# Attention: in each block of scores, the first-pass scores of the pair five ahead are put in front of the second-pass scores

## The chip, the core and the metric

The kernel runs as one launch on one core of a Trainium2 chip. The core's engines (TensorE for matrix products, VectorE, ScalarE, GpSimd, and SyncE for transfers) each work through a list of their own in order and wait for each other by semaphores. The metric is the device time of one run in microseconds (us). In the rows PE is TensorE, PEld its loading of weights, DVE VectorE, ACT ScalarE and POOL GpSimd.

## What is computed

Four layers are computed for 8 sequences (batches) of 256 tokens with 128 features. The change touches only the four multi-head attentions, each of 16 heads of size 8. The first one reads:

```python
q = jnp.einsum('bse,hde->bhsd', x, Wq) + bq[None, :, None, :]
k = jnp.einsum('bse,hde->bhsd', x, Wk) + bk[None, :, None, :]
v = jnp.einsum('bse,hde->bhsd', x, Wv) + bv[None, :, None, :]
scores = jnp.einsum('bhsd,bhtd->bhst', q, k) / jnp.sqrt(jnp.asarray(D, x.dtype))
w = jax.nn.softmax(scores, axis=-1)
o = jnp.einsum('bhst,bhtd->bhsd', w, v)
...
return o @ Wo.T + bo
```

Attention 1 adds a causal mask; attention 2 turns q and k by fixed angles first; attention 3 has no biases.

## The kernel before

The program is a row of stages with a fence of all engines after each. The four attentions are stages of their own (`attention_pe`, `attention_dve`, `attention_act`, `attention_pool`, each called with a = 0 to 3), so that whatever an attention takes longer, the program takes longer.

Within an attention, the work is cut into 8 batches b, and a batch into 8 pairs of heads p. Every pair is scored twice. The **first pass**, `S1(b, p)` (L542), computes scores with queries on the partitions; VectorE takes each row's maximum from them (`red`, L728; in the causal attention two pieces, L725 and L726). Two pairs' maxima are put among the queries' columns (`maxima`, L736 and L738), TensorE transposes these (`T2`, L561) and ScalarE copies the result out (`q2`, L821). The **second pass**, `S2(b, p)` (L574), then computes the scores with keys on the partitions, the maximum already taken off, and ScalarE takes the exponential (`ex`, L832). TensorE multiplies with V (`AV`, L602); L840 copies the sums out, `TR` (L613) transposes them, VectorE divides (L745, L749), `OT` (L621) transposes back, L850 or L848 copies, `project_out` (L628) applies the output weights and VectorE adds the result (L760). For the batches ahead stand in the same lists: `project_qk_pe` (L409), which is copied out by L430 or L427; the split into bfloat16 pieces on GpSimd (L452 to L476); `T` (L524), which transposes half a batch, copied half by VectorE (L718) and half by ScalarE (L814); `project_v_pe` (L415).

S1, S2 and T write to a **ring** of three slots, of two PSUM banks each. Which slot a use takes is its place in the list that `ring_order` gives, modulo three, and `slot_free` makes it wait for the reader of the use three places before it: for `red` where that was an S1, for `ex` where it was an S2, for both copies where it was a T.

The first-pass scores run `LEAD = 5` pairs ahead. TensorE's list, written out by hand, has eight **blocks** a batch, `scores(b, k)`: in block k stand S2(b, k) and S1 of pair k + 5 (of the next batch from k = 3 on). Below, S1(8) to S1(12) are the next batch's pairs 0 to 4. Between the blocks stand, in order: T2(1) and AV of the last batch's pairs 6 and 7 behind block 0; T and TR behind 1; T2(2) and OT behind 2; L409 and L628 behind 3; T2(3) and AV(0, 1) behind 4; T and AV(2, 3) behind 5; T2 of the next batch and TR behind 6; L415 and AV(4, 5) behind 7. Batches 6 and 7 have no L409, and in the last batch S1 ends with block 2.

Of the kernel before, what the change touches and what calls it, by code (L numbers as in the profile page):

```python
# [56 lines left out]
def build(nc, packs, x_in, out, sorted_in, sorted_out, stop=99):  # L57
    with ExitStack() as ctx:
# [122 lines left out]
        def ring_order():  # L181
            order = [("T", 0, 0), ("T", 0, 1)] + [("S1", 0, p) for p in range(LEAD)]
            for b in range(BATCH):
                for k in range(PAIRS):
                    order.append(("S2", b, k))
                    b1, p1 = divmod(PAIRS * b + k + LEAD, PAIRS)
                    if b1 < BATCH:
                        order.append(("S1", b1, p1))
                    if k in (1, 5) and b + 1 < BATCH:
                        order.append(("T", b + 1, k // 4))  # L190
            return order

        LEAD = 5
        RING = ring_order()
        RING_AT = {use: i for i, use in enumerate(RING)}

        def slot_of(kind, b, i):
            return 2 * (RING_AT[kind, b, i] % 3)
# [204 lines left out]
        def head_rows(h):  # L403
            return slice(SLOT * h, SLOT * h + SLOT)


        def project_qk_pe(pe, a, b):
            for t in range(TPB):
                ins = nc.tensor.matmul(bank7[:, t * SEQ:(t + 1) * SEQ], xT[:, (2 * b + t) * P:(2 * b + t + 1) * P],  # L409
                                       ATT[a]["w"][:, 0:2 * P], start=True, stop=True)  # L410
            ins.then_inc(proj_done, 1)
# [85 lines left out]
        def attention_pe(pe, a):  # L497
# [3 lines left out]
            def slot_free(kind, b, i):  # L501
                at = RING_AT[kind, b, i]
                if at < 3:
                    return
                was, b0, i0 = RING[at - 3]
                if was == "T":
                    pe.wait_ge(tev_dve, 2 * (8 * a + b0) + i0 + 1)
                    pe.wait_ge(tev_act, 2 * (8 * a + b0) + i0 + 1)
                elif was == "S1":
                    pe.wait_ge(red_done, 8 * (8 * a + b0) + i0 + 1)  # L510
                else:
                    pe.wait_ge(exp_done, 8 * (8 * a + b0) + i0 + 1)
# [16 lines left out]
            def S1(b, p):  # L529

                B = 8 * a + b
                slot_free("S1", b, p)
                s = slot_of("S1", b, p)
                if p % 4 == 0:
                    pe.wait_ge(tev_dve, 2 * B + 1 + p // 4)
                if p % 4 == 2:
                    pe.wait_ge(tev_act, 2 * B + 1 + p // 4)
                for t in range(TPB):
                    keys = (t + 1) * P if causal else SEQ
                    at = t * P if causal else t * SEQ  # L540
                    for h in range(2):
                        ins = nc.tensor.matmul(ring[:, s + h, at:at + keys],  # L542
                                               qkT[b % 2][head_rows(h), p, 0, t * P:(t + 1) * P],
                                               qkT[b % 2][head_rows(h), p, 1, 0:keys], start=(t == 0),
                                               stop=not causal, skip_group_check=True)
                if causal:
                    for t in range(TPB):
                        for h in range(2):
                            ins = nc.tensor.matmul(ring[:, s + h, 2 * t * P:(2 * t + 1) * P], identb[:, :],
                                                   maskb[:, t, t * P:(t + 1) * P], start=False, stop=(t == 1),  # L550
                                                   skip_group_check=True)
                ins.then_inc(s1_done, 1)
# [12 lines left out]
            def S2(b, p):  # L565

                B = 8 * a + b
                slot_free("S2", b, p)
                s = slot_of("S2", b, p)
                pe.wait_ge(q2_evac, 4 * B + p // 2 + 1)  # L570
                for t in range(TPB):
                    from_q = t * P if causal else 0
                    for h in range(2):
                        ins = nc.tensor.matmul(ring[:, s + h, t * SEQ:(t + 1) * SEQ - from_q],  # L574
                                               qkT[b % 2][head_rows(h), p, 1, t * P:(t + 1) * P],
                                               q2T[head_rows(h), p // 2 % 2, p % 2, from_q:SEQ],
                                               start=(t == 0), stop=not causal, skip_group_check=True)
                if causal:
                    for t in range(TPB):
                        for h in range(2):  # L580
                            ins = nc.tensor.matmul(ring[:, s + h, t * SEQ:t * SEQ + P], identb[:, :],
                                                   maskTb[:, t, t * P:(t + 1) * P], start=False, stop=(t == 1),
                                                   skip_group_check=True)
                ins.then_inc(s2_done, 1)
# [46 lines left out]

            def scores(b, k):

                S2(b, k)
                b1, p1 = divmod(PAIRS * b + k + LEAD, PAIRS)
                if b1 < BATCH:
                    S1(b1, p1)

            project_qk_pe(pe, a, 0)
            project_v_pe(pe, a, 0, bank6)  # L640
# [9 lines left out]
            for b in range(BATCH):  # L650
                B = 8 * a + b
                more = b + 1 < BATCH
                scores(b, 0)
                if b:
                    pe.wait_ge(v_evac, B + 1)
# [3 lines left out]
                if b:  # L659
                    AV(b - 1, 6)  # L660
                    AV(b - 1, 7)
                scores(b, 1)
                if more:
                    T(b + 1, 0)
                if b:
                    TR(b - 1, 1)
                scores(b, 2)
                pe.wait_ge(q2_evac, 4 * B + 2)
                T2(b, 2)
# [1167 lines left out]
        @block.tensor  # L1837
        def _(pe):
            c = new_counts()
            for n, phase in enumerate(PHASES):  # L1840
                arrivals(pe, phase, n)
                if phase[0] == "norm":
                    norm_pe(pe, c, phase[2])
                elif phase[0] == "attention":
                    attention_pe(pe, phase[1])
                elif phase[0] == "experts":
                    router_pe(pe, c, phase[1])
                    if phase[1] == 1:
                        experts_pe(pe, phase[1])
                    else:  # L1850
                        sorted_pe(pe, phase[1])
                elif phase[0] == "top":
                    top_pe(pe, c)
                elif phase[0] == "relative":
                    rel_pe(pe)
                elif phase[0] == "fold":
                    fold_pe(pe, c)
                fence(pe, c)
# [196 lines left out]
```

## Time and profile before

| | |
|---|---|
| three runs | 1357.02, 1356.3, 1355.65 us; median 1356.3 |
| the profiled execution | 1351.15 us, of which the span from first to last instruction is 1349.3 |
| granted TensorE clock, mean over the span | 0.865 of full speed |
| busy, share of the span | TensorE 1055.8 us (78%), VectorE 801.1 (59%), ScalarE 626.2 (46%), GpSimd 313.1 (23%) |
| first T to last L628, attentions 0, 1, 2, 3 | 35.93 to 175.57, 299.82 to 452.81, 917.25 to 1056.90, 1080.88 to 1220.36 |

The shares are means over stages with different limits, so what bounds an attention is read from its own stretch. A row of the timeline gives the start, the length, the engine, the line of the code, the tiles written and read, and how many instructions were put together; in brackets stands how long the engine had been idle and on what.

### The profile page before, as it was taken

To read this page: it belongs to the slowest core of one execution; us is meant where nothing else is said; L and a number is where in the kernel's file an instruction comes from. 1 tells how busy PE (TensorE), PEld (TensorE's weight loads), DVE (VectorE), ACT (ScalarE), POOL (GpSimd) and SP (SyncE) were. 2 spreads that over 40 slices of the span, in tenths; PEclk is the share of its full clock that TensorE was granted. 3 is DMA by queue.
4 is the path that set the end of the run, shared out by engine and by line. 5 is a ranking of instruction groups with operands and counts; after the bars stand their busy time and mean duration, and the time that the engine had idled before them with its cause. 6 is when DMAs were issued, how large, how long until landed. Compare 5 with 4: busy or idle time off the path is not lost. (4 is left out here: it accounts for less than half of the span.)

```text
span 1349.3 us, 26099 instructions
## 1 busy us (share of the span) xinstructions
PE 1055.8 (78%) x9450; PEld 738.7 (55%) x9450; DVE 801.1 (59%) x1911; ACT 626.2 (46%) x975; POOL 313.1 (23%) x521
## 2 busy tenths in 40 slices
PE   1899957529999689999579868967999589994290
PEld 1556536426666456666447757754665356653290
DVE  5799734457676454444452454457998489975151
ACT  1688822316666422222201524435888468882130
POOL 2444224442331000000000000005442133310534
PEclk9799967869999799999755989977999779996595
DMA  8000002230000000000300000000000000000122
GB/s 334 1 2 2 1 15 78 70 143 1 2 2 2 1 1 0 0 0 0 145 0 0 1 0 0 0 1 1 2 1 2 1 1 2 1 2 0 51 63 70
DMA packets 24465, 33.85 MB, mean 25 GB/s; under 512 B 2864, under 2 KB 22064, under 8 KB 23856
## 3 DMA queue, kind: packets, MB, share of 16 engines
q1 hardware_dynamic: 14832, 24.92, 5.1%
q0 software_dynamic: 2048, 4.20, 1.0%
q10 hardware_dynamic: 7488, 3.41, 0.9%
q8 instruction: 64, 1.05, 0.3%
q14 instruction: 33, 0.27, 0.1%
HBM read 24.07 MB, written 8.45 MB: 24 GB/s over the span
## 5 line engine op out<-in xcount | busy, mean ns | idle before, releaser
L832 ACT ACTIVATE work<-ring 128x1024 f32<-128x1024 f32 (+1 forms) x256 | 249.2, 973 | 78.4 <-PE ring L574 49.1
L728 DVE TENSOR_REDUCE mrow<-ring 128x4 f32<-128x1024 f32 x192 | 233.6, 1219 | 35.1 <-PE ring L542 35.1
L602 PE MATMUL bank<-work,Vaug 128*32 128x256 f32 (+1 forms) x2048 | 132.1, 371 | 1.9 <-DVE work L749 1.5
L1092 PE MATMUL ring<-xT,region_b 128*128 x256 | 122.6, 605 | 0.0
L455 POOL CAST Z<-work 128x512 bf16<-128x512 f32 (+1 forms) x120 | 80.3, 669 | 142.0 <-DVE work L430 71.0
L1128 ACT ACTIVATE work<-ring 128x512 f32<-128x512 f32 x64 | 38.1, 597 | 126.2 <-PE ring L1092 126.2
L1154 DVE TENSOR_TENSOR work<-work,ring 128x512 f32<-128x512 f32 x64 | 43.9, 688 | 87.8 <-ACT work L1128 87.5
L524 PE MATMUL ring<-identb,Z 128*128 128x128 bf16 x1024 | 76.5, 236 | 17.9 <-DVE Z L452 17.6
L1106 PEld LDWEIGHTS ring<-region_b,work 128*128 128x128 f32 x512 | 67.4, 194 | 37.6 <-issue 34.8
L821 ACT ACTIVATE work<-bank 128x512 bf16<-128x512 bf16 x128 | 76.4, 597 | 15.0 <-PE bank L561 14.6
L524 PEld LDWEIGHTS ring<-identb,Z 128*128 128x128 bf16 x1024 | 66.3, 106 | 29.5 <-DVE Z L452 19.5
L602 PEld LDWEIGHTS bank<-work,Vaug 128*32 128x32 f32 x2048 | 64.2, 109 | 32.2 <-issue 3.6
L1106 PE MATMUL ring<-region_b,work 128*128 128x128 f32 x512 | 69.0, 278 | 7.4 <-DVE work L1154 7.4
L1749 POOL COPY xg<-xn 128x256 f32<-128x256 f32 x8 | 3.1, 400 | 305.4 <-DVEq L279 247.7
L383 PE MATMUL ring<-common,xn 128*128 128x128 f32 x64 | 14.3, 417 | 75.9 <-ACT xn L359 75.9
L1092 PEld LDWEIGHTS ring<-xT,region_b 128*128 128x128 f32 x256 | 45.3, 196 | 34.1 <-issue 34.1
L458 POOL MEMSET Z<- 128x64 bf16 x28 | 4.6, 166 | 238.1 <-PE bank L561 238.1
L542 PE MATMUL ring<-qkT 64*128 64x256 bf16 (+1 forms) x512 | 52.5, 292 | 6.0 <-DVE qkT L718 5.4
L561 PE MATMUL bank<-identb,Z 128*128 128x128 bf16 x512 | 52.2, 226 | 4.1 <-DVE Z L738 2.1
L383 PEld LDWEIGHTS ring<-common,xn 128*128 128x128 f32 x64 | 13.0, 226 | 76.4 <-issue 76.4
L574 PE MATMUL ring<-work,qkT 64*128 64x256 bf16 (+1 forms) x512 | 50.6, 277 | 2.6 <-DVE mrow L728 1.2
L814 ACT ACTIVATE qkT<-ring 128x1024 bf16<-128x1024 bf16 x32 | 32.8, 1024 | 38.8 <-PE ring L524 38.8
(298 smaller groups left out, 2213.8 us busy)
## 6 DMA issues: line engine op xcount, KB each, us to landing
region_b<-in_pack SPq DMA_DIRECT2D x1, 4747.5 KB, 14.8
region_a<-in_pack SPq DMA_DIRECT2D x1, 4242.0 KB, 13.3
region_a<-in_pack SPq DMA_DIRECT2D x1, 3669.0 KB, 14.3
region_b<-in_pack SPq DMA_DIRECT2D x1, 3332.5 KB, 22.4
work<-sorted_in SPq DMA_DIRECT2D x52, 64.0 KB, 1.8
sorted_out<-work ACTq DMA_DIRECT2D x52, 64.0 KB, 1.6
sorted_in<-z SPq DMA_DIRECT2D x1, 1024.0 KB, 16.8
out<-x SPq DMA_DIRECT2D x1, 1024.0 KB, 5.1
```

The lines of the kernel that those rows point to most:

```text
L455: return g.tensor_copy(dst, src.unsqueeze(2).to_broadcast([P, R, count, HD]))
L524: ins = nc.tensor.transpose(ringb[:, s + p // 2, at:at + P], Zb[b % 2][:, w, t, 8 * h + 2 * p:8 * h + 2 * p + 2, :], identb[:, :])
L542: ins = nc.tensor.matmul(ring[:, s + h, at:at + keys], qkT[b % 2][head_rows(h), p, 0, t * P:(t + 1) * P], qkT[b % 2][head_rows(h), p, 1, 0 ...
L561: ins = nc.tensor.transpose(bank7b[:, at:at + P], Zb[b % 2][:, 0, t, 2 * p:2 * p + 2, :], identb[:, :])
L574: ins = nc.tensor.matmul(ring[:, s + h, t * SEQ:(t + 1) * SEQ - from_q], qkT[b % 2][head_rows(h), p, 1, t * P:(t + 1) * P], q2T[head_rows( ...
L602: ins = nc.tensor.matmul(bank6[32 * j:32 * j + 32, g * SEQ + from_q:(g + 1) * SEQ], Vaug[:, b % 2, t, 32 * head:32 * head + 32], PT[:, PT_ ...
L728: g.tensor_reduce(mrow[:, p, :], ring[:, s:s + 2, :].rearrange("p h (t n) -> p (h t) n", t=2), AX_X, ALU.max).then_inc(red_done, 1)
L821: g.activation(q2T[:, j % 2, :, :], bank7b[:, 0:512].rearrange("p (a n) -> p a n", a=2), ACT.Copy).then_inc(q2_evac, 1)
L832: g.activation(PT[:, PT_SLOT[p], :].rearrange("p (h n) -> p h n", h=2)[:, :, 0:width], ring[:, s:s + 2, 0:width], ACT.Exp, scale=SC).then_ ...
L1092: ins = nc.tensor.matmul(ring[:, 2 * (k % 2) + part, :], w1[:, e * F + part * f * P + fc * P:e * F + part * f * P + fc * P + P], rows, sta ...
L1106: ins = nc.tensor.matmul(ring[:, 4 + e % 2, t * P:(t + 1) * P], hb[:, k % HR, t * P:(t + 1) * P], w2[:, (e * f + fc) * P:(e * f + fc + 1) ...
L1154: g.tensor_tensor(hb[:, k % HR, :], sg[:, k % HR, :], ring[:, 2 * (k % 2), :], ALU.mult).then_inc(h_ready, 1)
```

## The change

In `ring_order` and in `scores(b, k)` the two members of a block change places: S1 of the pair five ahead is issued first, and S2 behind it. Since the ring's list is turned with it, both also take other slots and wait for other readers.

```diff
@@ ring_order
             for b in range(BATCH):
                 for k in range(PAIRS):
-                    order.append(("S2", b, k))
                     b1, p1 = divmod(PAIRS * b + k + LEAD, PAIRS)
                     if b1 < BATCH:
                         order.append(("S1", b1, p1))
+                    order.append(("S2", b, k))
                     if k in (1, 5) and b + 1 < BATCH:
                         order.append(("T", b + 1, k // 4))
@@ attention_pe
             def scores(b, k):
 
-                S2(b, k)
                 b1, p1 = divmod(PAIRS * b + k + LEAD, PAIRS)
                 if b1 < BATCH:
                     S1(b1, p1)
+                S2(b, k)
```

At the start of attention 0, TensorE's list has before, from S1(4) on (L542 is S1, L574 is S2, L561 is T2, L524 is T):

```order
L542 MATMUL ring<-qkT 128x256 x4
L574 MATMUL ring<-work,qkT 128x256 x4
L542 MATMUL ring<-qkT 128x256 x4
L561 MATMUL bank<-identb,Z 128x128 x4
L574 MATMUL ring<-work,qkT 128x256 x4
L542 MATMUL ring<-qkT 128x256 x4
L524 MATMUL ring<-identb,Z 128x128 x16
```

The same stretch of TensorE's list now:

```order
L542 MATMUL ring<-qkT 128x256 x8
L574 MATMUL ring<-work,qkT 128x256 x4
L561 MATMUL bank<-identb,Z 128x128 x4
L542 MATMUL ring<-qkT 128x256 x4
L574 MATMUL ring<-work,qkT 128x256 x4
L524 MATMUL ring<-identb,Z 128x128 x16
```

S1(5) has moved in front of S2(0), S1(6) in front of S2(1), and T, which stood behind S1(6), now stands behind S2(1).

Block 3 of batch 0 and the L409 behind it, on TensorE before, with the semaphores that a row waits for (`red_done` is VectorE's reduction, `exp_done` the exponential, `tev_dve` and `tev_act` the two copies of T, `q2_evac` L821):

```order
L574 MATMUL ring<-work,qkT 128x256 [waits q2_evac,tev_act,tev_dve]
L574 MATMUL ring<-work,qkT 128x256 x3
L542 MATMUL ring<-shared 128x256 [waits tev_dve,exp_done]
L542 MATMUL ring<-shared 128x256 x3
L409 MATMUL bank<-region_a,xT 128x256 [waits q2_evac]
```

The same block now:

```order
L542 MATMUL ring<-shared 128x256 [waits tev_dve,tev_act]
L542 MATMUL ring<-shared 128x256 x3
L574 MATMUL ring<-work,qkT 128x256 [waits q2_evac,red_done]
L574 MATMUL ring<-work,qkT 128x256 x3
L409 MATMUL bank<-region_a,xT 128x256 [waits q2_evac]
```

S1(8) now waits for T's copies in S2(3)'s stead, and S2(3) waits for a reduction, that of S1(7). The lists of VectorE and ScalarE are the same before and now.

## Rows read from the trace of the kernel before

**Rows 1.** Stretches, one batch each of attentions 0 and 1: busy times, granted clock.

```profile
78.88:95.00 16.12, 15.75 (x203) 9.80 (x200) 14.62 (x25) 13.48 (x18) 7.10 (x14) 1.00 0.01 2
381.35:399.85 18.50, 18.50 (x267) 12.67 (x264) 13.12 (x33) 12.44 (x18) 6.53 (x12) 1.00 0.01 2
```

**Rows 2.** Timeline, TensorE, attention 0, batch 2: start, length, line, tiles.

```profile
80.77 0.39 PE L574 MATMUL ring<-work,qkT 64*128 64x256 bf16 x4
...
81.00 0.38 PE L542 MATMUL ring<-qkT 64*128 64x256 bf16 x4
...
81.31 1.07 PE L524 MATMUL ring<-identb,Z 128*128 128x128 bf16 x16
...
84.90 1.13 PE L409 MATMUL bank<-region_a,xT 128*128 128x256 f32 x4
...
87.50 1.10 PE L602 MATMUL bank<-work,Vaug 128*32 128x256 f32 x16
...
91.09 0.39 PE L574 MATMUL ring<-work,qkT 64*128 64x256 bf16 x4
...
93.33 0.71 PE L415 MATMUL bank<-region_a,xT 128*128 128x128 f32 x4
```

**Rows 3.** Timeline, VectorE, the same batch.

```profile
81.42 1.23 DVE L728 TENSOR_REDUCE mrow<-ring 128x4 f32<-128x1024 f32 x1 [0.21 <-PE ring L542]
...
82.56 0.68 DVE L718 COPY shared<-ring 128x1024 bf16<-128x1024 bf16 x1
...
83.65 1.21 DVE L728 TENSOR_REDUCE mrow<-ring 128x4 f32<-128x1024 f32 x1
...
86.34 0.68 DVE L430 TENSOR_TENSOR work<-bank,region_a 128x512 f32<-128x512 f32 x1
```

**Rows 4.** Timeline, ScalarE, the same batch.

```profile
91.77 1.02 ACT L832 ACTIVATE work<-ring 128x1024 f32<-128x1024 f32 x1
```

**Rows 5.** Line 738 in this batch: shortest, median, longest in ns; starts.

```profile
L738 DVE TENSOR_TENSOR Z<-mrow,Z x4: 197/384/697, 81.0 to 93.6; 128x8 bf16<-128x8 f32 x4
```

**Rows 6.** Timeline, GpSimd, the same batch.

```profile
93.56 0.67 POOL L476 TENSOR_TENSOR work<-work,Z 128x256 f32<-128x256 f32 x1
```

**Rows 7.** Timeline, TensorE, start of attention 0.

```profile
45.81 0.60 PE L542 MATMUL ring<-qkT 64*128 64x256 bf16 x4 [0.18 <-DVE mrow L728]
...
48.51 1.89 PE L524 MATMUL ring<-identb,Z 128*128 128x128 bf16 x16
...
52.91 1.13 PE L409 MATMUL bank<-region_a,xT 128*128 128x256 f32 x4
```

**Rows 8.** Timeline, VectorE, start of attention 0.

```profile
46.10 2.35 DVE L728 TENSOR_REDUCE mrow<-ring 128x4 f32<-128x1024 f32 x2
...
54.18 0.69 DVE L430 TENSOR_TENSOR work<-bank,region_a 128x512 f32<-128x512 f32 x1
```

**Rows 9.** Timeline, ScalarE, last batch of attention 0.

```profile
162.65 1.02 ACT L832 ACTIVATE work<-ring 128x1024 f32<-128x1024 f32 x1 [0.16 <-PE ring L574]
```

**Rows 10.** Timeline, VectorE, start of attention 1.

```profile
310.88 0.68 DVE L726 TENSOR_REDUCE mrow<-ring 128x2 f32<-128x512 f32 x1
```

**Rows 11.** Timeline, TensorE, start of attention 1.

```profile
311.79 1.06 PE L524 MATMUL ring<-identb,Z 128*128 128x128 bf16 x16
```

**Rows 12.** Timeline, TensorE, attention 1, batch 4.

```profile
386.12 0.34 PE L574 MATMUL ring<-work,qkT 64*128 64x256 bf16 x4
...
386.72 0.34 PE L542 MATMUL ring<-qkT 64*128 64x128 bf16 x4
...
388.87 1.08 PE L409 MATMUL bank<-region_b,xT 128*128 128x256 f32 x4
```

**Rows 13.** Timeline, ScalarE, attention 1, batch 4.

```profile
387.65 0.60 ACT L821 ACTIVATE work<-bank 128x512 bf16<-128x512 bf16 x1
```

**Rows 14.** Timeline, ScalarE, attention 1, last batch.

```profile
441.90 0.38 ACT L848 ACTIVATE work<-bank 128x256 f32<-128x256 f32 x1
```

**Rows 15.** Timeline, TensorE, attention 1, last batch.

```profile
442.33 0.71 PE L628 MATMUL bank<-region_b,work 128*128 128x128 f32 x4
```

## The prediction

> **What bounds the kernel now.** I first asked for the busy times of one steady batch in an attention without a mask and in the causal one [rows 1]. In the causal batch TensorE is busy 18.50 of 18.50 us: there only TensorE's own work counts. In the other (attention 0; attentions 2 and 3 look the same) it is busy 15.75 of 16.12, at full granted clock, VectorE 14.62 and ScalarE 13.48. So TensorE bounds both; the mask-free batch also holds short waits, and the change can only exchange these. I then read each engine's timeline through that batch to see which wait ends last at each place [rows 2 to 4], and the first and last batches, where the engines are not yet, or no longer, in step [rows 7 to 15].
>
> **What changes in the waits.** A use waits for the reader of the use three places back. Before, S2(k) mostly waited for the reduction of S1(k+3), issued two blocks earlier, and S1(k+5) for the exponential of S2(k-1), one block earlier. Now S2(k) waits for the reduction of S1(k+4), one block earlier, and S1(k+5) for the exponential of S2(k-2), two blocks earlier. The reduction, 1.23 us long, gets the short rope, and the exponential, 1.02, the long one [rows 3, 4]. No instruction is added or removed; S1 and S2 have the same shape, so TensorE's work stays. Besides, S1 comes about 0.23 earlier within a block and S2 0.23 later (80.77 to 81.00); in the causal attention, where four mask products follow each, 0.60 (386.12 to 386.72) [rows 2, 12].
>
> **A steady mask-free batch.** Take batch 2 with block 1 starting at 80.77 as before. S1(6) now stands there and S2(1) at 81.00; the reduction can start 0.42 behind its S1 (81.00 to 81.42), thus at 81.19. T stays at 81.31 and ends at 82.38 [rows 2, 3]. VectorE's copy of T starts then, at about 82.41 instead of 82.56, and the chain behind it (copy, two small steps, then the reduction of S1(7)) keeps its 1.09 (82.56 to 83.65): that reduction starts at 83.50 and ends at 84.71 [rows 3]. Now S2(3) waits for it and starts at 84.76. L409 follows a score product by 0.31 (as 81.00 to 81.31), so at 85.07 instead of 84.90: 0.17 late. But what matters of L409 is L430 on VectorE, and the adding and AV behind it. L430 needs 1.27 from L409's start (52.91 to 54.18, where TensorE had it waiting) [rows 7, 8], so it starts at 86.34. Before, VectorE itself started it only at that same 86.34, because the reduction of S1(8) was in front; that one is now earlier. AV(0, 1) thus stays at 87.50, and the loss is given back [rows 2, 3].
>
> In the second half, S2(6) was at 91.09; S1(11) takes its place, S2(6) stands at 91.32 and can be read by ScalarE 0.42 later, at 91.74. Its exponential started at 91.77 before, behind ScalarE's own copy of AV's bank, so it starts there still, and L821 behind it still releases L415 at 93.33 [rows 2, 4]. S2(7) waits for the reduction of S1(11) until 91.09 + 0.42 + 1.23 = 92.74, which that same wait of L415 hides. The batch comes out at 16.12 as before. I take 0 with bounds of -0.1 and +0.1 a batch, since at three places two chains meet within less than that; some six steady batches in each of three attentions make this -1.8 to +1.8.
>
> **The start of a mask-free attention.** Here the engines begin empty and VectorE's reductions run back to back (two in 2.35 from 46.10) [rows 8]. Before, S2(1) waited for the first of these two (S1(4)'s, over at about 47.3) and S1(6) came right behind it. Now S1(6) takes that place, and S2(1) waits for the second (S1(5)'s): 46.10 + 2.35 + 0.05 = 48.50. T follows by about 0.55 (a score product takes 0.60 here [rows 7]): 49.05 instead of 48.51. The 16 transposes, the exponentials and L409 all queue behind, and nothing waits in front of them that could absorb it: **+0.55**. Lower bound 0.2, if TensorE's queue makes up part; upper 0.8.
>
> **The end of a mask-free attention.** In the last two batches there is no L409 or L430 to hide S2's delay: what decides is L628, behind the copy of OT, which on ScalarE stands behind S2(2)'s exponential. That exponential waited 0.16 for its scores already [rows 9], so up to 0.23 passes on; batch 6 returns some of it, since its adding no longer stands behind a late reduction. Between 0 and 0.23, I take +0.1. Together 0.55 + 0.1 = 0.65, for three attentions **1.95**.
>
> **The causal attention.** At its start S2(1) again waits for the reduction of S1(5), over at 310.88 + 0.68 = 311.56 [rows 10]; S2(1) at 311.61 and its products and mask, about 0.5, put T at 312.11 instead of 311.79 [rows 11]: **+0.32**. In a steady block S2(2) stands 0.60 later, so its exponential and L821 too: L821 then ends at 387.65 + 0.60 + 0.60 = 388.85 and releases L409 at 388.91, against 388.87 before [rows 12, 13]: +0.04, six times **0.24**. In the last batch the copy in front of L628 started at 441.90 and ended 0.05 before L628 [rows 14, 15]: 0.60 late, it makes L628 0.60 late. The batch before has the same pattern with some slack (no L409): between 0 and 0.60, I take 0.3. Sum 0.32 + 0.24 + **0.9** = 1.46.
>
> **Sum.** 1.95 + 1.46 = 3.4 us on the profiled execution's 1351.15 (its span of 1349.3 and 1.85 around it, which the change leaves alone): 1354.55 there. The median of the runs shown is 5.15 above that execution, so I set the same 3.4 on it: **1359.7**. The terms' own bounds give some 1357.3 to 1363. What a measurement can tell from no change is 0.2%, 2.7 us; the forecast lies a little beyond it.
>
> **Rivals.** *Absorbed (no change).* The starts cost less than I read, since the same waits reappear as shorter ones a few blocks on, and only the causal end is left: about +1, 1357.3. For it: in the steady batch a loss of 0.17 vanished in just that way. Against: at the starts VectorE has no idle time in front of the deciding reduction.
>
> *VectorE meets GpSimd more often (slower).* L738, 128x8 elements, takes 0.20 at its shortest and 0.70 at its longest, in the last of its four places in a batch [rows 5], where it starts with a GpSimd instruction (93.56 + 0.67 = 94.23) and ends behind it (93.58 + 0.70 = 94.28) [rows 5, 6]. Behind it stands the reduction of S1(12), for which S2(0) of the next batch now waits. S2(0) is due about when that reduction, shifted as above, ends, so any second blocked instruction (up to 0.50 more) would come through in full. At half of that, 0.25 in each of 18 batches, 4.5 more: 1364.2. It decides from about 0.15 a batch, where it would be as large as the start's loss. Against: moved 0.2 earlier, L738 meets the tail of another GpSimd instruction rather than the whole of this one, which would help.
> The Trainium skill, page "SBUF — State Buffer", section "SBUF: two separate sides", says that VectorE and GpSimd share a pair of SBUF ports as an exclusive lock, held for a whole instruction, and that the loser is fully blocked. By that rule the price hangs on which GpSimd instruction is met, up to the rival's sum; the trace agrees, with the 0.05 between the two ends.
>
> *VectorE paces the loop (faster).* If reductions were what everything waits for, getting S1 0.23 earlier would shorten each of 18 batches by 0.23, 4.1 us, and at the starts, too, nothing would be lost but the causal attention's 1.46: 1353.6 or a little under. It decides from 0.23 a batch. For it: VectorE is the second busiest, and L430 was late because of a reduction. Against: 1.5 us of a batch VectorE is idle, 0.21 of it right before the reduction at 81.42, on TensorE [rows 1, 3].
>
> That the change doesn't do what it says is no case: in the lists the two have changed places on TensorE and nothing else has.
>
> **How the numbers follow.** My forecast 0.45, absorbed 0.25, GpSimd 0.18, VectorE pacing 0.12. A quarter of my forecast's own spread lies under 2.7 us: 0.11 of its 0.45. Slower by over 0.2%: 0.34 + 0.18 = 0.52. Within: 0.11 + 0.25 and 0.02 of the pacing case, 0.38. Faster: 0.10. The range runs from 1353, just under the pacing case, to 1366, past the GpSimd case.
>
> **What would show it.** Right: S2(3) waits for VectorE's L728 in every mask-free batch by some 0.5, its batches stay within 0.1 of 16.12, waits of S1 for the exponential are gone, T in batch 0 stands 0.5 later against the first T, and in the causal attention L628 of the last batch 0.6 later. Wrong: a batch other than 16.12 by 0.2 or more (S2(0) waiting for L728 would point to GpSimd; VectorE without idle time and a shorter batch to pacing), or starts that show no delay.

## The result, and the profile after

| | before | after |
|---|---|---|
| median of 5 runs each | 1356.3 us (1352.52 to 1358.42) | 1363.9 us (1359.41 to 1366.88) |
| ratio, 95% interval | | 1.0058 [1.003, 1.0086] |
| profiled execution | 1351.15, span 1349.3, mean granted clock 0.865 | 1363.9, span 1362.1, clock 0.859 |

The change makes the kernel slower by about 7.6 us (0.58%; the interval allows 4.1 to 11.7); it was forecast to by 3.4. The first question is where the two traces part. For that I cut each span into the four attentions (first T to last L628, as in the table of before) and the stretches between them. The first column of runs, "before again", is a control described below: the kernel before, profiled once more.

| us | before | before again | after | after again |
|---|---|---|---|---|
| attention 0, no mask | 139.64 | 139.64 | 140.63 | 140.62 |
| attention 1, causal | 152.99 | 152.97 | 154.19 | 154.19 |
| attention 2, no mask | 139.65 | 139.63 | 140.64 | 140.62 |
| attention 3, no mask | 139.48 | 139.45 | 140.46 | 140.45 |
| the four together | 571.76 | 571.69 | 575.92 | 575.88 |
| stages outside them | 777.54 | 778.81 | 786.18 | 785.32 |
| of these, between attentions 1 and 2 | 464.44 | 461.87 | 466.83 | 466.81 |
| and behind attention 3 | 128.94 | 129.56 | 132.45 | 131.58 |

An attention's length repeats to 0.03 us from one profile to the next. The four together cost +4.1 to +4.2, near the 3.4 forecast. The stages outside, whose instructions the change doesn't touch, are longer by 6.5 to 8.6, and the forecast had nothing for them. (The stretches ahead of attentions 0 and 1 differ, too, but before again has them about as long as after.)

**The steady batch.** This is TensorE in attention 0, batch 2, of the kernel after: start, length, line, tiles, and in brackets the idle time before it with what ended it. Everything is 2.26 later than in [rows 2], since the attention starts 1.72 later and has lost its start's 0.53 by then.

```profile
83.03 0.39 PE L542 MATMUL ring<-qkT 64*128 64x256 bf16 x4
83.26 0.38 PE L574 MATMUL ring<-work,qkT 64*128 64x256 bf16 x4
83.58 1.07 PE L524 MATMUL ring<-identb,Z 128*128 128x128 bf16 x16
...
86.29 0.39 PE L542 MATMUL ring<-shared 64*128 64x256 bf16 x4
87.05 0.39 PE L574 MATMUL ring<-work,qkT 64*128 64x256 bf16 x4 [0.37 <-DVE mrow L728]
87.37 1.13 PE L409 MATMUL bank<-region_a,xT 128*128 128x256 f32 x4
...
89.78 1.09 PE L602 MATMUL bank<-work,Vaug 128*32 128x256 f32 x16
...
93.37 0.39 PE L542 MATMUL ring<-shared 64*128 64x256 bf16 x4
...
95.61 0.71 PE L415 MATMUL bank<-region_a,xT 128*128 128x128 f32 x4
```

VectorE in the same batch, to read beside [rows 3]:

```profile
85.78 1.21 DVE L728 TENSOR_REDUCE mrow<-ring 128x4 f32<-128x1024 f32 x1
...
88.61 0.69 DVE L430 TENSOR_TENSOR work<-bank,region_a 128x512 f32<-128x512 f32 x1
...
91.02 0.64 DVE L738 TENSOR_TENSOR Z<-mrow,Z 128x8 bf16<-128x8 f32 x1
...
95.43 0.42 DVE L736 CAST Z<-mrow 128x8 bf16<-128x8 f32 x1
95.89 0.20 DVE L738 TENSOR_TENSOR Z<-mrow,Z 128x8 bf16<-128x8 f32 x1
```

The loss and its return show as they were worked out. S2(3) stands 0.76 behind S1(8) and waits for the reduction at 85.78. L409 comes at 87.37, 0.21 later in the batch than before (84.90 + 2.26 = 87.16). L430 starts at 88.61, and AV and L415 are late by 0.02 only (87.50 and 93.33, each plus 2.26). L415 of batches 1 to 5 comes every 16.13 or 16.14 us.

**The start.** The same columns, TensorE at the start of attention 0, to read beside [rows 7]:

```profile
37.65 3.60 PE L524 MATMUL ring<-identb,Z 128*128 128x128 bf16 x32 [4.30 <-DVE Z L452]
...
49.09 0.61 PE L542 MATMUL ring<-qkT 64*128 64x256 bf16 x4 [0.41 <-DVE mrow L728]
50.22 0.61 PE L574 MATMUL ring<-work,qkT 64*128 64x256 bf16 x4 [0.52 <-DVE mrow L728]
50.76 1.89 PE L524 MATMUL ring<-identb,Z 128*128 128x128 bf16 x16
```

S2(1), at 50.22, waits for S1(5)'s reduction. T comes 50.76 - 37.65 = 13.11 behind the first T, against 48.51 - 35.93 = 12.58 before [rows 7]: +0.53.

**The end.** VectorE, attention 0, at the end of the batch before the last; then ScalarE and TensorE in the last batch:

```profile
151.88 1.22 DVE L728 TENSOR_REDUCE mrow<-ring 128x4 f32<-128x1024 f32 x1
153.02 0.41 DVE L760 TENSOR_TENSOR x<-x,bank 128x256 f32<-128x256 f32 x1
```

```profile
165.35 1.02 ACT L832 ACTIVATE work<-ring 128x1024 f32<-128x1024 f32 x1 [0.45 <-PE ring L574]
166.75 0.48 ACT L850 ACTIVATE work<-bank,region_a 128x256 f32<-128x256 f32 x1
```

```profile
164.92 0.39 PE L574 MATMUL ring<-work,shared 64*128 64x256 bf16 x4
...
167.28 0.71 PE L628 MATMUL bank<-region_a,work 128*128 128x128 f32 x4 [1.09 <-ACT work L850]
```

TensorE before, the same L628:

```profile
164.58 0.71 PE L628 MATMUL bank<-region_a,work 128*128 128x128 f32 x4 [0.61 <-ACT work L850]
```

The exponential of S2(2) starts 0.43 behind its scores, the copy L850 stands behind it, and L628 waits 1.09 for the copy, where before it waited 0.61. Against the attention's first T, L628 is at 129.63; before, it started at 164.58, so at 128.65. Of these +0.98, 0.53 are the start's and 0.08 the steady batches'. So the last two batches cost 0.37; attentions 2 and 3 are longer by about the same 0.99 and 0.98 in all.

**The causal attention.** Here L628 of the last batch is 1.20 late against the first T (before: 299.82 and [rows 15]).

```profile
304.20 3.60 PE L524 MATMUL ring<-identb,Z 128*128 128x128 bf16 x32 [4.38 <-DVE Z L452]
...
316.49 1.06 PE L524 MATMUL ring<-identb,Z 128*128 128x128 bf16 x16
...
447.91 0.71 PE L628 MATMUL bank<-region_b,work 128*128 128x128 f32 x4 [0.62 <-ACT work L848]
```

T is at 12.29 instead of 311.79 - 299.82 = 11.97 [rows 11]: +0.32. Of the rest, 0.17 comes by the first L415, nothing in the steady batches (each 18.50), 0.23 in the batch before the last and 0.48 in the last.

**The stages outside.** The largest single pieces are the routers behind attentions 1 and 3, 32 products of 128x8 each (L961). (A third one, of 128x14 behind attention 0, took 5.6 and 6.6 in the two profiles of before and 7.0 in both of after.) These are the rows of the first of them: before again, then after again.

```profile
469.89 4.49 PE L961 MATMUL bank<-region_b,xT 128*128 128x8 f32 x32 [0.87 <-DVEq L279]
```

```profile
472.30 6.99 PE L961 MATMUL bank<-region_b,xT 128*128 128x8 f32 x32 [0.87 <-DVEq L279]
```

The same 32 products in the same order take 4.49 or 6.99. The stretches around them tell why (columns: stretch, its length, busy time of TensorE, its weight loads, VectorE, ScalarE and GpSimd with instruction counts, granted clock, share and rate of the DMA). Before again, then after:

```profile
467.00:470.00 3.00, 2.13 (x11) 1.73 (x10) 1.50 (x2) 0.87 (x2) 0.00 (x0) 0.62 0.00 0
470.00:473.00 3.00, 3.00 (x27) 3.00 (x27) 0.00 (x0) 0.00 (x0) 0.00 (x0) 0.95 0.00 0
473.00:476.00 3.00, 3.00 (x9) 2.04 (x10) 1.38 (x5) 0.00 (x0) 0.00 (x0) 0.50 0.00 0
```

```profile
473.00:476.00 3.00, 3.00 (x16) 3.00 (x15) 0.00 (x0) 0.00 (x0) 0.00 (x0) 0.50 0.00 0
476.00:479.00 3.00, 3.00 (x16) 3.00 (x15) 0.00 (x0) 0.00 (x0) 0.00 (x0) 0.50 0.00 0
```

In before again the granted clock is up when the router begins at 469.89: it is 0.96 from 469.20 to 469.90, behind 16 products of L383 (from 465.37, 3.64 us) and a short idle time. It is 0.95 over the next stretch, and back at 0.50 from 473.00 on, near the router's end. After, the clock is at 0.50, the lower of its two levels (1.2 of 2.4 GHz), for all of the router, although the same 16 products stand ahead of it (after again: from 467.78, 3.65 us). Behind attention 3 the same router takes 4.95 (before again) and 6.99 (after). The two together, read from the groups of instructions (count, busy us, mean ns, idle), before again and after:

```profile
L961 PE MATMUL bank<-region_b,xT 128*128 128x8 f32 x64 | 9.4, 288 | 1.8 <-DVEq L279 1.8
```

```profile
L961 PE MATMUL bank<-region_b,xT 128*128 128x8 f32 x64 | 14.0, 362 | 1.8 <-DVEq L279 1.8
```

That is 4.6 us, or 3.9 against the first profile of before, which had 10.1. With the attentions' 4.1 to 4.2 it makes 8.0 to 8.8. The medians differ by 7.6, and by 9.3 in the later runs. The Trainium skill, page "TensorE: Matmul & The Clock Gate", section "Part 1: The HAM clock gate", says that the lower clock is the resting state and that activity of TensorE releases it. The rows agree only in part: behind the same 16 products the clock rose in before again and not after, and after, the clock stayed at 0.50 although the router kept TensorE busy for 6.00 of the 6.00 us shown.

### The profile page after: what moved, and what is told of

The parts are those of the page before. It is cut to its first block and busy times, and to the rows that moved or that the text cites. A ratio compares the mean times of both kernels' runs of the same rounds, so it can differ in the third digit from the quotient of the medians.

```text
span 1362.1 us, 26099 instructions
## 1 busy us (share of the span) xinstructions
PE 1060.8 (78%) x9450; PEld 744.2 (55%) x9450; DVE 805.2 (59%) x1911; ACT 623.6 (46%) x975; POOL 315.1 (23%) x521
## 5 line engine op out<-in xcount | busy, mean ns | idle before, releaser
L728 DVE TENSOR_REDUCE mrow<-ring 128x4 f32<-128x1024 f32 x192 | 233.6, 1219 | 32.1 <-PE ring L542 31.9
L524 PE MATMUL ring<-identb,Z 128*128 128x128 bf16 x1024 | 76.5, 236 | 17.5 <-DVE Z L452 17.5
L821 ACT ACTIVATE work<-bank 128x512 bf16<-128x512 bf16 x128 | 76.1, 594 | 14.6 <-PE bank L561 14.6
L524 PEld LDWEIGHTS ring<-identb,Z 128*128 128x128 bf16 x1024 | 66.2, 106 | 28.6 <-DVE Z L452 19.2
L383 PE MATMUL ring<-common,xn 128*128 128x128 f32 x64 | 14.5, 422 | 76.0 <-ACT xn L359 76.0
L542 PE MATMUL ring<-qkT 64*128 64x256 bf16 (+1 forms) x512 | 52.6, 294 | 7.0 <-DVE qkT L718 5.4
L574 PE MATMUL ring<-work,qkT 64*128 64x256 bf16 (+1 forms) x512 | 49.5, 273 | 8.0 <-DVE mrow L728 7.6
L383 PEld LDWEIGHTS ring<-common,xn 128*128 128x128 f32 x64 | 13.1, 227 | 76.4 <-issue 76.4
L561 PE MATMUL bank<-identb,Z 128*128 128x128 bf16 x512 | 51.7, 225 | 3.1 <-DVE Z L738 2.1
L574 PE MATMUL ring<-work,shared 64*128 64x256 bf16 (+1 forms) x512 | 47.8, 265 | 3.3 <-DVE mrow L728 3.3
```

Source lines behind the costliest of these rows:

```text
L524: ins = nc.tensor.transpose(ringb[:, s + p // 2, at:at + P], Zb[b % 2][:, w, t, 8 * h + 2 * p:8 * h + 2 * p + 2, :], identb[:, :])
L542: ins = nc.tensor.matmul(ring[:, s + h, at:at + keys], qkT[b % 2][head_rows(h), p, 0, t * P:(t + 1) * P], qkT[b % 2][head_rows(h), p, 1, 0 ...
L561: ins = nc.tensor.transpose(bank7b[:, at:at + P], Zb[b % 2][:, 0, t, 2 * p:2 * p + 2, :], identb[:, :])
L728: g.tensor_reduce(mrow[:, p, :], ring[:, s:s + 2, :].rearrange("p h (t n) -> p (h t) n", t=2), AX_X, ALU.max).then_inc(red_done, 1)
L821: g.activation(q2T[:, j % 2, :, :], bank7b[:, 0:512].rearrange("p (a n) -> p a n", a=2), ACT.Copy).then_inc(q2_evac, 1)
```

## The experiments

**1. Both kernels again**, for what repeats.

> The kernel before, once more. The four attentions, each from its first T to its last L628, summed to 571.8 us in the profile of before and to 575.9 in that of the changed kernel; what lies outside them was 777.5 and 786.2. Theory A (the change costs only what the attentions show, 4.2 us; the other 8.6 between the two profiles is a difference from run to run in stages that the change doesn't touch): attentions 571.8 within 0.3, the rest off from 777.5 by several us in either direction. Theory B (the change also lengthens what lies outside the attentions): the rest 777.5 within 1.

> The changed kernel, once more. Theory A: attentions 575.9 within 0.3, the rest anywhere within the spread that the unchanged kernel shows, time 4 us over before within the interval. Theory B: the rest some 786 again and over that of the kernel before on the same chip by about 8, time 8 to 12 us over before.

Measured: before again 1355.12, ratio to the runs of before 1.0004 [0.9993, 1.0015]; after again 1364.34, ratio 1.0069 [1.0051, 1.0087], that is +9.3 with some 2.4 either way. Their stages stand in the table above. The attentions' 4.2 are a little under half of it, and below the interval's lower end of 6.9. The stages outside took 785 us again, so their greater length came back with the changed kernel. What else differs is the clock in the stages outside, and there one kernel differs from itself, too: the 16 products of L1557, some 200 us behind attention 1, took 3.7 in before again and 6.0 in the first profile of before (6.1 in both of after).

**2. One list alone.** The change turns two lists. What does each do by itself?

```diff
 scores(b, k) alone, ring_order as before
-                S2(b, k)
                 b1, p1 = divmod(PAIRS * b + k + LEAD, PAIRS)
                 if b1 < BATCH:
                     S1(b1, p1)
+                S2(b, k)
```

> Only TensorE's list is turned (S1 in front of S2); the ring's list stays as before, so S1(k+5) goes on waiting for the exponential of S2(k-1), which now stands later. Theory A (what counts is which reader gets the short way back): mask-free attentions about +0.5 us each, as S1 there has 0.1 to 0.5 of room; in the causal one S2's exponentials come 0.60 later and S1(8) must wait for that of S2(2) until about 0.5 past its place, S1(12) 0.3: 0.8 a batch, some 5 in all. Attentions together 578.5, +6.5 on the time. Rival (the waits are all absorbed by later ones): attentions within 1 of 571.8.

```diff
 ring_order alone, scores(b, k) as before
-                    order.append(("S2", b, k))
                     b1, p1 = divmod(PAIRS * b + k + LEAD, PAIRS)
                     if b1 < BATCH:
                         order.append(("S1", b1, p1))
+                    order.append(("S2", b, k))
```

> Only the ring's list is turned; S2 still stands in front of S1 in TensorE's list, so that S2(k) waits for the reduction of an S1 that stands a place later than in the changed kernel. Theory A: the reduction is late for S2(0), S2(3) and S2(7): a mask-free batch about 17.1 instead of 16.12 us, a causal one 20.2 instead of 18.5, the attentions together some 25 to 30 us longer, time 1382 to 1386. Rival (absorbed): attentions within 2 of the changed kernel's 575.9.

Measured: TensorE's list alone 1369.75, ratio 1.012 [1.01, 1.014], attentions +13.7 (causal +9.8, the others 1.2 to 1.4). The ring's list alone 1391.71, ratio 1.0265 [1.0242, 1.0288], attentions +34.0 (causal +15.3, the others 6.2 to 6.3). Both signs and the order are as expected, both sums are larger, above all in the causal attention. Batch by batch the sizes are near those expected: a causal batch takes 19.33 with TensorE's list alone (18.50 and 0.8 were expected), and with the ring's alone a batch takes 16.78 without a mask (17.1 expected) and 20.06 in the causal attention (20.2). Most of the surprise stands at the causal start, where the first L415 comes 3.4 and 4.4 later against the first T than before. In both kernels the granted clock is back at 0.50 there (from 317.14 to 320.54, and from 323.50 to 326.80), where before has 1.00 (311.80 to 315.20). So a part of these sums, which no run separates, is the clock's.

The lists of waits (whole program: who waits, for whom; us, count, longest) of before, of TensorE's list alone, of the ring's alone, and of the change as it is:

```profile
PEld ring L574 <- DVE mrow L728: 23.9, 54, 0.7
...
PEld ring L542 <- ACT work L832: 7.2, 30, 0.6
```

```profile
PEld ring L542 <- ACT work L832: 61.3, 125, 1.2
```

```profile
PEld ring L574 <- DVE mrow L728: 77.2, 120, 1.7
```

```profile
PEld ring L574 <- DVE mrow L728: 24.6, 54, 1.0
...
PEld ring L542 <- ACT work L832: 20.2, 57, 0.4
```

A weight load (PEld) can wait without TensorE's products waiting. The products' own waits are 25.1 us of S1 for the exponential with TensorE's list alone, and of S2 for L728 35.8 us with the ring's alone, 10.9 in the change and 1.2 before.

Where only TensorE's list is turned, S1 stands ahead of S2 but still uses the slot of the nearer exponential. Where only the ring is turned, S2 goes first and needs the reduction issued one block before. The theory of the prediction, that the reader with the short way round decides, is borne out; what the change loses is little only because both lists turn.

**3. The start, the middle and the end of an attention, apart.** A rule chooses for each block which of the two orders it has, in both lists:

```diff
+        def s1_first(b, k):
+            return b > 0 or k > 1
@@ ring_order
-                    order.append(("S2", b, k))
                     b1, p1 = divmod(PAIRS * b + k + LEAD, PAIRS)
-                    if b1 < BATCH:
-                        order.append(("S1", b1, p1))
+                    ahead = [("S1", b1, p1)] if b1 < BATCH else []
+                    if s1_first(b, k):
+                        order.extend(ahead + [("S2", b, k)])
+                    else:
+                        order.extend([("S2", b, k)] + ahead)
```

and the same in `scores`. So the first two blocks are as before, the rest as after.

> The changed order, but the first two blocks of batch 0 as before. Theory A: the wait of S2(1) for the reduction of S1(5) is gone: mask-free attentions 0.54 shorter than the changed kernel's 140.63 (140.1), the causal one 0.3 to 0.5 shorter than 154.19 (153.8); attentions together 573.9. Rival (the start's loss comes back at the next blocks): attentions within 0.5 of 576.0.

Three more differ from it only in the rule. `0 < b < 6`, the new order in the steady batches alone:

> The changed order in batches 1 to 5 alone, batches 0, 6 and 7 as before. Theory A (the cost lies at the start and the end, a steady batch costs nothing): attentions within 0.4 of before's 571.7. Rival (the steady batches carry the cost): 574 or more.

`b == 0 and k < 2`, the new order in the first two blocks alone:

> The changed order in the first two blocks of batch 0 alone. Theory A: S2(1) waits for the reduction of S1(5) as in the changed kernel, so each mask-free attention is 0.54 longer than before and the causal one 0.3 to 0.5; attentions together 573.7. Rival (the loss is taken back while the engines are still out of step): within 0.5 of 571.7. Outside the attentions, by theory B2, whatever the later coming of the stages makes of TensorE's clock: the 64 products of L961 between 9.4 and 14.0.

`b < 6`, the last two batches as before:

> The changed order in batches 0 to 5, batches 6 and 7 as before. Theory A: start and steady part remain (0.53 and 0.08 a mask-free attention, 0.49 the causal one), the end's 0.38 and 0.7 are gone: attentions together 574.0. Rival (the end's cost is only pushed to another batch): 576. Outside the attentions as in the run with the start alone, since the stages come at nearly the same times.

| | attentions 0, 1, 2, 3 | sum | ratio to before |
|---|---|---|---|
| start undone | 140.14, 153.87, 140.15, 139.94 | 574.10 | 1.0021 [1.0007, 1.0035] |
| middle only | 139.70, 152.98, 139.71, 139.52 | 571.91 | 0.9997 [0.9986, 1.0009] |
| start only | 140.18, 154.42, 140.18, 140.00 | 574.78 | 1.0016 [1.0006, 1.0027] |
| end undone | 140.83, 153.47, 140.24, 140.08 | 574.62 | 1.0023 [1.0011, 1.0035] |

The middle alone costs nothing that the runs can tell: each of its attentions lies within 0.08 of before. The start alone costs an attention without a mask 0.52 to 0.55, and undoing it gives back 0.49 to 0.52. Undoing the end gives back 0.38 to 0.40 in attentions 2 and 3, and 0.72 in the causal one, the 0.23 + 0.48 read above. So start and end are the cost within the attentions without a mask, but for the 0.08 of the middle, and they add up. In the causal attention undoing the start gives back only the 0.32 at T; the 0.17 that came up to the first L415 stays (24.79 behind the first T, against 24.62 before) and is gone in the middle alone (24.61). It belongs to blocks 2 to 7 of batch 0.

Two values missed: the causal attention with the start alone, 1.43 longer than before where 0.3 to 0.5 was expected, and attention 0 with the end undone, some 0.6 longer than attentions 2 and 3 have it. The rows of granted clock explain both. The causal start, before and then with the start alone (columns as above):

```profile
304.40:308.40 4.00, 2.85 (x36) 1.53 (x36) 3.90 (x10) 0.48 (x2) 1.24 (x3) 0.96 0.00 0
308.40:312.40 4.00, 3.39 (x50) 2.25 (x48) 3.86 (x12) 3.59 (x5) 0.00 (x0) 1.00 0.02 4
```

```profile
308.00:312.00 4.00, 3.26 (x29) 1.81 (x28) 3.87 (x10) 0.11 (x1) 1.29 (x3) 0.50 0.00 0
312.00:316.00 4.00, 4.00 (x36) 2.10 (x35) 3.50 (x10) 2.74 (x4) 0.00 (x0) 0.50 0.00 0
```

Before, the clock is up (0.96) over the four us that begin 4.6 us behind the first T; with the start alone it is at 0.50 until at least 12.5 us behind it. T of batch 1 stands 13.41 behind the first T there (316.87 - 303.46), 1.12 later than in the kernel after, whose clock was up at the same place (0.92 from 308.70 to 312.70). Attention 0 with the end undone ran at 0.78 from 53 to 61 us, where after had 0.98. So an attention's length, too, repeats only as long as the clock rises at the same place in it.

**4. Lateness without the change.** If the stages outside differ because they come later, and not because of the order in the attentions, then any delay of that size should do it. The kernel before, with the transposes of one half batch issued twice in each attention (same data into the same place, so that the result stays):

```diff
-                for p in range(4):
+                for p in ((0, 1, 2, 3) * 2 if b == 4 and h == 0 else range(4)):
```

> The order of before; only one T of batch 4 is issued twice (16 transposes more in each attention, of the same data into the same place). In the trace of before such a T takes 0.91 to the next product, so each attention gets some 0.9 longer, the four 3.6 together, about what the changed order costs them (4.3). Theory B2 (the time outside the attentions hangs on when the stages behind them come, because TensorE's clock falls and rises at other places in them; the order as such is nothing to them): the stages outside change too, by up to some 2.5 us at a place, for instance the router's L961 behind attention 1 at 4.5 or 7.0 us; their sum, 777.5 and 778.8 in two profiles of before, may come to some 785. Rival (something in the changed order itself reaches into those stages): outside 777 to 779, L961 at 4.5, time 3.6 over before.

Issued three times:

> As the run with one T twice, but three times: each attention some 1.8 longer, 7.3 together. Theory B2: the stages outside come at other times again, so their sum is neither that of before nor need it be larger than with the shorter delay; L961 is near 4.5 or near 7.0. Rival: outside 777 to 779, time 7.3 over before.

Measured: twice, 1360.22, ratio 1.0042 [1.0026, 1.0059], that is +5.7 with some 2.3 either way; attentions +3.2, stages outside 782.99, 4.2 to 5.5 more than in the two profiles of before. That sum alone shows little: the middle alone of the third experiment, whose attentions are not longer, has 782.1 outside. Its routers:

```profile
L961 PE MATMUL bank<-region_b,xT 128*128 128x8 f32 x64 | 14.0, 362 | 1.8 <-DVEq L279 1.8
```

This is the row of the kernel after, digit for digit, in a kernel with the order of before. So the new order is not needed for the routers' 4 us. All profiles, by how much longer the four attentions are (against 571.7):

| kernel | attentions, us | the two routers, us |
|---|---|---|
| before, twice | 0 | 10.1, 9.4 |
| middle only | +0.2 | 9.9 |
| start undone | +2.4 | 10.3 |
| end undone | +2.9 | 10.4 |
| start only | +3.1 | 12.2 |
| order of before, one half batch's transposes twice | +3.2 | 14.0 |
| after, twice | +4.2 | 14.0, 14.0 |
| order of before, one half batch's transposes three times | +6.8 | 11.8 |
| TensorE's list alone | +13.7 | 11.7 |
| the ring's list alone | +34.0 | 11.8 |

Whatever their order, the kernels whose attentions are longer by 3.1 us or more have 11.7 to 14.0, and the others 9.4 to 10.4. Where the two took 11.7 to 12.2, one of them took 7.0 and the other 4.7 to 5.2, so the price doesn't grow with the delay. In these profiles, then, the longer routers go with the lateness and not with the order; but eight of the ten kernels have a single profile. That lateness makes up all that the change costs outside the attentions is not shown: by the medians the padded kernel costs 2.5 us more than its attentions, with 2.3 either way, and the change 5.1 with 2.4 either way.

Three times: the six executions took 1364.31 to 1366.87, but for one of 1336.82, whose mean granted clock was 0.881 where the others had 0.860 to 0.862. They give no single time to set against before. In the profile, taken on one of the five, the attentions are 6.8 longer than before.

## Why the prediction was right or wrong

- **The steady batch without a mask, 0 within 0.1: right.** 0.01 to 0.02 a batch. S2(3)'s wait (0.37, where some 0.5 was named), L409's 0.17 (0.21) and its return at L430 are in the rows. The 1.27 from L409 to L430 was read where L430 shows no wait for L409 [rows 8], as it stood right behind a reduction; the size holds all the same, 1.24 here (87.37 to 88.61). One sign of it was wrong: waits of S1 for the exponential aren't gone. On the weight loads of attention 0 there are 14 of 5.7 us in all, against 10 of 2.3. They cost nothing there, since TensorE's products show no wait for an exponential in attention 0 of either trace.
- **The start without a mask, +0.55: right**, 0.53 and, by itself, 0.52 to 0.55.
- **The end without a mask, +0.1: wrong in size**, 0.37. Two parts failed. The batch before the last was to return some, as its adding would no longer stand behind a late reduction. It lost 0.09 instead: the reduction of S1(8) still stands right in front of the adding (151.88 and 153.02). And the last batch passes on 0.28, not at most 0.23: the exponential waits 0.45 where it had waited 0.16 [rows 9].
- **The causal start, +0.32: right** at T; 0.17 more came up to the first L415, which I had not followed. **The steady causal batches, +0.24: wrong**, nothing: the +0.04 read from L821 doesn't pass on. **The end, 0.3 + 0.6:** 0.23 + 0.48. Sum 1.20 against 1.46.
- **GpSimd meeting VectorE: did not happen.** L738 in the last of its four places takes 0.20 where it took 0.70 [rows 5]. The meeting moved to L736 ahead of it (0.42, where it took 0.18); the third place of L738, which took 0.57 before, takes 0.64. In attention 0 the two lines together took 16.09 instead of 16.85. The Trainium skill, page "SBUF — State Buffer", section "SBUF: two separate sides", describes the pair of ports that the two engines share as an exclusive lock for a whole instruction. The trace agrees: L736 ends at 95.85, within 0.03 of the GpSimd instruction that it meets (95.21 + 0.61 = 95.82).
- **VectorE pacing: did not happen**, since no batch got shorter. **Absorbed: did not happen**, since the starts cost all that was read.
- **The sum within the attentions, 3.4 against 4.2: partly luck.** The three without a mask cost 2.96 instead of 1.95, the causal one 1.20 instead of 1.46, and the two errors have opposite signs. Two smaller sums don't come out as written: with every term at its lower bound the forecast gives 1356.3 (0.6 - 1.8 + 1.16 = 0.0) and not 1357.3, and the GpSimd case is as large as the start's loss from about 0.1 a batch (0.55 over six batches), not 0.15.
- **The step from the attentions to the time ("so I set the same 3.4 on it"): wrong**, and the larger part of the miss. It took everything outside the attentions as unchanged, since its instructions are, and so had no term for it; its stages were 6.5 to 8.6 longer. The direction came out, and that the time lies in the range is luck for this part, as the range reaches so far up for the sake of the GpSimd case, which did not happen. Of the 7.6 us only some 4.2 have the cause that was forecast. Most of the others are the routers at the lower clock, and the padded kernel shows that a delay alone, without the new order, can bring these. What stays open is why the clock falls and rises just where it does, and so how a given delay turns into a price. In the later runs the medians differ by 6.9 to 11.8, more than the attentions' 4.2, so not the profiles alone are longer outside. That this is the routers in most executions is argued from the sums (8.0 to 8.8 against 7.6 and 9.3), since only a profiled execution shows its stages.

## What to carry to other kernels

Where a ring has readers on two engines, turn the issue order and the ring's order together: each alone cost 14 and 34 us in the attentions here, both together 4. When a steady loop gives a delay back, look for the cost in its first and last rounds, where the same delay has nothing in front of it to hide behind. And before a difference of half a per cent is given to a change, cut the span by stages and look at the granted clock of those that weren't changed; a padded kernel helps to tell whether lateness alone does the same.

## What the runs showed that was not expected

- In kernels whose earlier stages were 3.2 and 4.2 us longer, a later, untouched router of 32 small products took 7.0 us instead of 4.5 to 5.1, with the granted clock at its lower level throughout. Where they were 6.8 us and more longer, one of the two such routers took 7.0 and the other 4.7 or 4.8.
- The same kernel's executions spread over 6 to 7 us (before, 25 runs: 1350.09 to 1357.36), while its attentions, where the clock rises at the same place, repeat to a few hundredths of a us.
- One execution of the kernel with two extra rounds of transposes took 1336.82 us at a mean granted clock of 0.881, below every run of the kernel before. As far as one execution shows, the clock has more to give here than the order of two instructions takes.
- No version beat the kernel before: the nearest, the new order in the steady batches alone, is equal to it.
